# Where the gate's feature sums are made: accumulated by ScalarE, or added up by GpSimd

**Trace summary.** How to read it: one execution, slowest core, us unless ns; L and a number is a source line. 1 busy time by engine, 2 the same in 40 slices (tenths; PEclk the granted TensorE clock), 3 DMA queues, 4 the chain that set the end, 5 groups by cost and what they waited for, 6 DMA issues and landing times.

```text
span 1668.4 us, 43474 instructions
## 1 busy us (share of the span) xinstructions
PE 1504.2 (90%) x18000; PEld 658.8 (39%) x18000; DVE 1457.1 (87%) x1522; ACT 1296.1 (78%) x1487; POOL 91.1 (5%) x109
## 2 busy tenths in 40 slices
PE   4797899997899999999999999999999999999896
PEld 2454445545543344343333434443343344334211
DVE  3575677775589998999899899989999998999998
ACT  1344444443499999899989999998999899999996
POOL 2000001111001001000100000010001000000100
PEclk8999999999899999999999999999999999999998
DMA  9999999997633772577187447725771873476034
GB/s 209 222 224 184 221 234 235 241 230 165 143 37 83 184 197 28 137 193 153 30 200 181 77 101 185 182 38 141 179 149 30 203 195 60 118 186 157 4 102 126
DMA packets 218251, 248.68 MB, mean 149 GB/s; under 512 B 145608, under 2 KB 145936, under 8 KB 218096
## 3 DMA queue, kind: packets, MB, share of 16 engines
q1 hardware_dynamic: 214304, 236.15, 62.5%
q0 software_dynamic: 3792, 10.29, 2.0%
HBM read 162.51 MB, written 83.89 MB: 148 GB/s over the span
## 4 chain that ended last, share of the span: by engine, by line
PE 45%; issue 25%; ACT 22%; DVE 3%; DMA 3%; POOL 1%; SPq 0%; POOLq 0%; DVEq 0%; PEldq 0%; ACTq 0%
PE ps L600 30%; ACT y_buf L726 20%; PE ps L470 8%; PE ps L482 6%; DMA big_h<-x 2%; DVE big_h L969 2%; ACT g_all L667 1%; ACT big_f L672 1%; DVE big_h L841 0%; DVE big_h L832 0%; PE ps L458 0%; PE ps L433 0%; SPq L357 0%; POOL modes_scratch L784 0%; POOL gt L793 0%
## 5 line engine op out<-in xcount | busy, mean ns | idle before, releaser
L726 ACT ACTIVATE y_buf<-ps,w_sel 128x1024 f32<-128x1024 f32 x576 | 621.6, 1114 | 72.7 <-PE ps L600 72.7
L969 DVE SCALAR_TENSOR_TENSOR big_h<-y_buf,gate,big_h 128x2048 f32<-128x2048 f32 x288 | 667.9, 2348 | 4.7 <-ACT y_buf L726 2.4
L600 PE MATMUL ps<-big_f,w_sel 64*64 64x512 f32 x4608 | 595.3, 605 | 53.0 <-ACT y_buf L726 53.0
L969 DVE SCALAR_TENSOR_TENSOR big_h<-y_buf,big_h 128x2048 f32<-128x2048 f32 x144 | 328.1, 2289 | 16.4 <-ACT y_buf L726 10.7
L726 ACT ACTIVATE y_buf<-ps,w_cols 128x1024 f32<-128x1024 f32 x288 | 312.2, 1113 | 23.1 <-PE ps L600 23.0
L600 PE MATMUL ps<-big_f,w_sh 64*64 64x512 f32 x2304 | 300.4, 602 | 20.4 <-ACT y_buf L726 19.9
L600 PEld LDWEIGHTS ps<-big_f,w_sel 64*64 64x64 f32 x4608 | 137.4, 132 | 408.9 <-ACT y_buf L726 301.6
L832 DVE CUSTOM_DVE_ANT_0 big_h<-big_h 128x576 f32<-128x576 f32 x256 | 178.0, 755 | 57.0 <-DMA big_h<-x 52.4
L841 DVE SCALAR_TENSOR_TENSOR big_h<-big_h,alpha,ps 128x1024 f32<-128x1024 f32 x144 | 183.6, 1275 | 24.4 <-PE ps L470 23.5
L470 PEld LDWEIGHTS ps<-c_ix,g_all 64*64 64x64 f32 x3840 | 161.5, 188 | 71.5 <-issue 68.5
L433 PE MATMUL ps<-big_h,c_by 64*64 64x384 f32 x1536 | 148.3, 518 | 36.2 <-DMA big_h<-x 36.1
(11 more groups left out here) (138 smaller groups left out, 712.9 us busy)
## 6 DMA issues: line engine op xcount, KB each, us to landing
big_h<-x SPq DMA_DIRECT2D x128, 576.0 KB, 11.2
big_h<-x SPq DMA_DIRECT2D x144, 512.0 KB, 7.5
out<-big_h SPq DMA_DIRECT2D x144, 512.0 KB, 5.9
big_h<-modes_scratch SPq DMA_DIRECT2D x128, 64.0 KB, 3.5
modes_scratch<-big_f POOLq DMA_DIRECT2D x16, 256.0 KB, 6.7
modes_scratch<-big_f POOLq DMA_DIRECT2D x32, 128.0 KB, 6.9
w_sel<-p_experts SPq DMA_DIRECT2D x32, 32.5 KB, 1.8
y_buf<-k_ws POOLq DMA_DIRECT2D x1, 512.0 KB, 10.5
```

Source lines behind the costliest of these rows:

```text
L600: i = mm(ps[to, 2 * c + q, :], w[rows, :], big_f[rows, v * PAIR + p * BANK:v * PAIR + (p + 1) * BANK], start=True, stop=True)
L726: a(y_buf[m % YBUFS][:, :, c, :], ps[:, 2 * c:2 * c + 2, :], ACT.Gelu, bias=bias).then_inc(s_gelu, 1)
L969: stt(hv, y_buf[m % YBUFS].rearrange("p q j n -> p q (j n)"), 0.5 if i < SBLOCKS else gate[:, k:k + 1], hv, MUL, ADD)\
```

**Old kernel.**

- time, median of 3 runs: 1674.1 us (1673.68 to 1675.87)
- profiled execution, its own time: 1670.09 us
- profiled execution, span: 1668.4 us
- mean granted TensorE clock: 0.982
- TensorE busy: 1504.2 us, 90%
- VectorE busy: 1457.1 us, 87%
- ScalarE busy: 1296.1 us, 78%
- GpSimd busy: 91.1 us, 5%

**Reference program.**

```python
feats = gelu(conv1x1(h, fe_w, fe_b))                       # 64 -> 64 channels
shared = sum(gelu(conv1x1(feats, shared_w[s], shared_b[s])) / 2 for s in range(2))
gf = feats.mean(axis=(2, 3))                               # one number for each channel
h1 = gelu(bn(gf @ g1_w.T + g1_b))
a = gelu(h1 @ ca_w1.T + ca_b1) @ ca_w2.T + ca_b2
h1 = h1 * sigmoid(2.0 * a)
h2 = gelu(bn(h1 @ g2_w.T + g2_b))
vals, idx = top_k(h2 @ g3_w.T + g3_b, 4)                   # 4 of 16 experts
wts = softmax(vals / 2.0)
out = shared + sum(gelu(conv1x1(feats, expert_w[e], expert_b[e])) * wt) + residual
```

**Change tried.** ScalarE's Gelu of a pair of features no longer accumulates along the columns into `gf_parts`, and the accumulator isn't read. GpSimd adds the two 512-column halves of each pair to `gf_sum`, one after the other, each behind a semaphore of the add before: 35 operations of 128x512 for each image (one for the first pair, two for each of the other 17). VectorE's `gate_means` waits for the last of them and sums 512 columns in place of 18. `w_sel` is allocated with 65 columns an expert in place of 128, which are those that are used.

```diff
-        gf_parts = sb("gf_parts", [P, PAIRS])
+        gf_sum = sb("gf_sum", [P, BANK])
...
-        w_sel = sb("w_sel", [P, TOPK, E * E // 2])
+        w_sel = sb("w_sel", [P, TOPK, C + 1])
...
                 a(big_f[:, v * PAIR:(v + 1) * PAIR].rearrange("p (a n) -> p a n", a=2), ps[:, bank:bank + 2, :], ACT.Gelu,
-                  bias=febias[:, b:b + 1], accum_out=gf_parts[:, v:v + 1]).then_inc(s_feat, 1)
+                  bias=febias[:, b:b + 1]).then_inc(s_feat, 1)
...
+            def feature_sums(b, pairs):
+
+                for v in pairs:
+                    pool.wait_ge(s_feat, OPEN + b * PAIRS + v + 1)
+                    if b and v == 0:
+                        pool.wait_ge(s_gd, 2 * b - 1)
+                    lo, hi = (big_f[:, v * PAIR + n * BANK:v * PAIR + (n + 1) * BANK] for n in range(2))
+                    if v:
+                        pool.wait_ge(s_fsum, 2 * (b * PAIRS + v) - b - 1)
+                        nc.gpsimd.tensor_tensor(gf_sum[:, :], gf_sum[:, :], lo, ALU.add).then_inc(s_fsum, 1)
+                        pool.wait_ge(s_fsum, 2 * (b * PAIRS + v) - b)
+                        nc.gpsimd.tensor_tensor(gf_sum[:, :], gf_sum[:, :], hi, ALU.add).then_inc(s_fsum, 1)
+                    else:
+                        nc.gpsimd.tensor_tensor(gf_sum[:, :], lo, hi, ALU.add).then_inc(s_fsum, 1)
+
+            feature_sums(0, range(PAIRS))
             for b in range(B):
                 pool.wait_ge(s_expo, 2 * b + 1)
                 nc.gpsimd.tensor_tensor(gt[:, 13:14], twos[:, 0:1], gt[:, 3:4], ALU.pow).then_inc(s_pow, 1)
                 pool.wait_ge(s_expo, 2 * b + 2)
                 nc.gpsimd.tensor_tensor(ex[:, :], twos[:, :], expo[:, :], ALU.pow).then_inc(s_pow, 1)
+                if b + 1 < B:
+                    feature_sums(b + 1, range(PAIRS))
...
             def gate_means(b):
 
-                dve.wait_ge(s_feat, OPEN + (b + 1) * PAIRS)
-                v.tensor_reduce(gt[:, 0:1], gf_parts[:, :], AX.X, ADD).then_inc(s_gd, 1)
+                dve.wait_ge(s_fsum, 2 * (b + 1) * PAIRS - b - 1)
+                v.tensor_reduce(gt[:, 0:1], gf_sum[:, :], AX.X, ADD).then_inc(s_gd, 1)
```

More of the change, by code:

```diff
@@ L304, in build @@
         s_srow, s_h, s_fe, s_feat = sem("s_rows_done"), sem("h_written"), sem("fe_done"), sem("feats_written")
+        s_fsum = sem("feats_summed")
         s_mm, s_ga, s_gd = sem("gate_matmul_done"), sem("gate_act_done"), sem("gate_dve_done")
```

**After the run.** Slower: a run takes 9.6% more time than it did.

The changed kernel takes 1835.5 us (median of 4 runs, 1832.3 to 1841.1) against 1675.0 us before: a ratio of 1.0963, 95% interval 1.0934 to 1.0991. Slower by 160.5 us. The profiled execution took 1832.31 us, its span is 1830.6 us.

The account below looks back on a forecast made before the run. The prediction took VectorE to bound the second stage; held adds and the gate's wait together add 12 to 23 us an image, 95 to 185 us over eight, likeliest 150, giving 1825 us, range 1705 to 1890 us.

Parts of the forecast that it names:

- The bound: Second stage, 490 to 1600 us: VectorE bounds it, busy 1071 of 1110 us; ScalarE's accumulator reads, 29 us at most, count nothing.
- The lock: Shared SBUF port: GpSimd and VectorE instructions with two SBUF operands keep each other out, whichever came first, for the full instruction.
- One add of two beside `image`: Of a pair's two GpSimd adds, the first can run beside VectorE's `image`, 1.28 us; the second holds up VectorE's next add.
- Held adds, 10 to 20 us an image: VectorE's adds in the second stage: some 17 an image held up by GpSimd's, 0.6 to 1.2 us each.
- The gate, the mis-sized term: `gate_means` on VectorE: waits for two more GpSimd adds, 1.2 to 2.4 us, and reduces 512 columns, about 0.4 us more.
- The sum: Held adds and gate together: 12 to 23 us an image, 95 to 185 us over eight images, likeliest 150.

**Why the prediction was right, and which terms were mis-sized.**

**The main cause.** GpSimd's adds, which read SBUF, and VectorE's adds, which read two operands from SBUF, do not run beside each other. With GpSimd's 280 adds replaced by writes of the same tile the kernel took 1685.8 us, 0.8% over before, in place of 9.6% over. The excess has two halves of nearly one size: VectorE's adds, held up by GpSimd's, are busy for 86.2 us more, and VectorE idles for 83.4 us more at the gate (66.8 for the sum, 16.6 in the next step) because GpSimd, held up by VectorE's adds, is behind.

**The bound.** The prediction took VectorE as the bound of the second stage, busy for 1071 of 1110 us, and counted nothing for ScalarE's 144 reads of 0.20 us. The second was right: without the accumulator and its reads, and with nothing put in their place, the ratio was 0.9992 (0.9973 to 1.0012). The first fits: VectorE's instructions and waits grew by 161.2 us together and the span by 162.2 us.

**The lock.** It read a GpSimd power of one column, 2.54 us beside a VectorE add and 0.56 us without, as GpSimd kept out, and expected VectorE to be kept out in turn, whichever came first. Both engines were kept out: a GpSimd add of 1.26 us spans mostly 3.1 to 5.6 us beside VectorE's adds, and a pair of VectorE's adds goes from 4.61 to 5.62 us. But not whichever came first: a waiting GpSimd add is at times passed over by VectorE's next add, and the pair then keeps its 4.61 us. The Trainium skill ("SBUF — State Buffer", section "Who interferes with whom") says that a VectorE instruction with two SBUF inputs contends with a GpSimd one that reads SBUF and not with one that only writes; the runs agree on both, 9.6% with the reads and 0.8% with writes alone.

**One add of two beside `image`.** The prediction let one of a pair's two adds run free beside `image`, the VectorE instruction that makes the next image's `h` and reads one operand from PSUM. It can: `image` kept 1.27 us with an add beside it, and with one add for each pair in place of two the kernel took 1684.8 to 1721.3 us in four runs (ratio 1.0119 without the slowest), not the 1757 us that an even price for each add gives. It need not: in the slowest of these runs VectorE's adds were held for 33.1 us in two of the eight images.

**Held adds, 10 to 20 us an image.** Measured 86.2 / 8 = 10.8 us, at the lower end. The price of one, 1.0 us, was within the 0.6 to 1.2 us assumed. The count, 17 in every image, was nearly met in the third, fifth and seventh (16 or 17); it was 10 in the second, fourth, sixth and eighth, where GpSimd was passed over for six cycles, and at most one in the first.

**The gate, the mis-sized term.** The prediction had VectorE wait at the gate "for two more adds, 1.2 to 2.4 us", and 0.4 us for the reduction over 512 columns. Measured: 8.4 us of wait and 0.5 us of reduction, and 2.1 us in the next step, 11 us an image. The step that failed is that GpSimd would be up to date when the last pair comes. It was so in three images, where two adds were left and the wait grew by 1.3 to 2.7 us, about as forecast. Ahead of four others GpSimd was passed over in six cycles: it did one add in 5.72 us while ScalarE delivered the work of two every 5.8 us. Six more adds were then left, eight in all, and VectorE, out of work, waited 12.12 us; in the first image twelve were left, 17.63 us. With the last three pairs' adds left out the second image's wait fell from 12.12 to 3.90 us and the kernel to 1766.3 us.

**The sum.** The held adds came out at the lower end of their term, the gate with its next step at four to seven times its estimate. That 161 us lies near the forecast of 150 is in part luck: one term came out low and the other far too high.

**The next step of the gate, +16.6 us.** TensorE idles 15.80 us at the second image's gate. Its granted clock, 1.00 from 650 to 668 us, is 0.63 of full speed from 668 to 683 us and 0.57 in the next 7 us, toward the lower of its two levels, 1.2 GHz, and the convolutions there take longer:

```profile
683.82 0.58 PE L630 MATMUL ps<-gt,w_g 128*128 128x1 f32 x2 [15.80 <-DVE gt L994]
...
685.66 3.58 PE L601 MATMUL ps<-big_f,w_sh 64*64 64x512 f32 x16
```

```profile
683.00:690.00 7.00, 6.18 (x84) 3.37 (x88) 5.08 (x3) 2.86 (x5) 0.04 (x1) 0.57 0.01 2
```

The second row is the busy time of each engine in those 7 us, with the granted clock third from the end. The same 16 matmuls at the same place in the kernel before:

```profile
646.62 1.96 PE L600 MATMUL ps<-big_f,w_sh 64*64 64x512 f32 x16
```

So VectorE waits 3.24 us for the gate's third matrix product in place of 0.94. The prediction had no such term.

**Open.** What decides whether a waiting GpSimd add comes in between two adds of VectorE or is passed over: in the changed kernel's trace a GpSimd add started 0.11 us behind a VectorE add (574.23 us) was passed over and one started 0.10 us behind (747.75 us) was let in. With one add for each pair both stretches of held adds began right behind an idle time of VectorE, but in the changed kernel they also begin without one. No run isolated it.

**What to carry to other kernels.**

Work given to an idle engine was not free here, because it reads SBUF beside a VectorE that is nearly always busy with instructions of two SBUF operands. Count each such GpSimd instruction at about its bare time, either on VectorE (a held add lost 1.0 us, GpSimd's add is 1.26 us long) or as backlog, and only what fits beside VectorE's instructions of one SBUF operand as free. A backlog is paid where someone first waits for its end, so look for that wait first, and count how many instructions can stand in line there. And relief for an engine that is not the bound (ScalarE's 144 reads here, 29 us by their records) was worth nothing.

**What the runs showed of the hardware.**

- Two VectorE adds that follow each other at once can pass over a GpSimd add that was there before the second: started at 580.01 us, 0.17 us after the first add, it ended at 585.58, after both, beside the next `image`. The Trainium skill ("SBUF — State Buffer", section "Who interferes with whom") has the issue order decide who blocks; here a GpSimd add that had started before the second VectorE add lost to it, and elsewhere in the same trace (966.49 us) one came in between.
- The pattern, once changed, keeps itself for the rest of an image's pairs of features: with one add for each pair VectorE's pairs took 4.61 us from 1331 us up to an idle time of 0.18 us at 1341 us, and 5.61 to 5.80 us for the next eleven. The same had happened behind an idle time of 0.34 us at 1172 us, and these two are the only times after 490 us when VectorE waited for `x`.
- A GpSimd add of 128x512 alone takes 1.26 us, a memset of the same tile 0.53 us, the latter also beside VectorE's adds.
